# A two-layer graph network: the node features are loaded in the second block instead of the first, in three parts

### Which function is being tuned?

```python
h = jnp.maximum(_layernorm(x), 0.0)
# layer 0: graph attention
h = h @ W
raw = leaky_relu((h @ a_src)[src] + (h @ a_dst)[dst], 0.2)
alpha = segment_softmax(raw, dst)              # over the edges of a receiver
x = x + elu(segment_sum(h[src] * alpha[:, None], dst) + bias0)
h = jnp.maximum(_layernorm(x), 0.0)
# layer 1: mean over the edges of a sender
a = edge_weight * (concatenate([h[src], h[dst]], -1) @ weight)
x = x + segment_sum(a, src) / maximum(counts, 1) + bias1
```

### What was edited?

The features' transfers leave the first block. The preparation of the edges gets a program for ScalarE that issues three: blocks 0 to 27 (`X_FIRST` is 28), blocks 28 to 96, and the 84 rows of the last block. The first counts on `s_x`, the other two, with the zeroing of the last block, on `s_xrest`. The node stage waits for `s_x` before its first round and for `s_xrest` ahead of its loop, whose first turn normalizes the second round and sums the third.

```diff
+X_FIRST = 4 * CB
...
-        s_xz = sem("x_padding_zeroed")
+        s_xrest = sem("x_padding_zeroed_and_rest_of_x_loaded")
...  first block
-            @block.scalar
-            def _(act):
-
-                act.wait_ge(s_xz, 1)
-                act.dma_start(x_sb[:, 0:NB - 1, :],
-                              x[0:(NB - 1) * P, :].rearrange("(b p) f -> p b f", p=P)).then_inc(s_x, 16)
-                act.dma_start(x_sb[0:N - (NB - 1) * P, NB - 1, :], x[(NB - 1) * P:N, :]).then_inc(s_x, 16)
-
             @block.vector
             def _(dve):
-                dve.memset(x_sb[:, NB - 1, :], 0.0).then_inc(s_xz, 1)
+                dve.memset(x_sb[:, NB - 1, :], 0.0).then_inc(s_xrest, 1)
...  preparation of the edges
+            @block.scalar
+            def _(act):
+
+                whole = NB - 1
+                act.dma_start(x_sb[:, 0:X_FIRST, :],
+                              x[0:X_FIRST * P, :].rearrange("(b p) f -> p b f", p=P)).then_inc(s_x, 16)
+                act.dma_start(x_sb[:, X_FIRST:whole, :],
+                              x[X_FIRST * P:whole * P, :].rearrange("(b p) f -> p b f", p=P)).then_inc(s_xrest, 16)
+                act.dma_start(x_sb[0:N - whole * P, whole, :], x[whole * P:N, :]).then_inc(s_xrest, 16)
...  node stage
-                dve.wait_ge(s_x, 32)
+                dve.wait_ge(s_x, 16)
...
                 norm_sums(dve, 0, rows(0), t, s)
                 norm_vector(dve, 0, rows(0), t, s, None, lambda: norm_sums(dve, 1, rows(1), t, s))
+                dve.wait_ge(s_xrest, 33)
                 with dve.Fori(0, NC // 2 - 2) as i:
```

### What does the profiler show before the change?

How to read it: one execution, slowest core, us unless ns; L and a number is a source line. 1 busy time by engine, 2 the same in 40 slices (tenths; PEclk the granted TensorE clock), 3 DMA queues, 4 the chain that set the end, 5 groups by cost and what they waited for, 6 DMA issues and landing times. The chain is left out here.

```text
span 4902.0 us, 99734 instructions
## 1 busy us (share of the span) xinstructions
PE 2541.9 (52%) x20884; PEld 2413.5 (49%) x20884; DVE 3052.0 (62%) x11650; ACT 2060.2 (42%) x6402; POOL 3233.1 (66%) x3179
## 2 busy tenths in 40 slices
PE   2556656565655555533223333544436664765655
PEld 2446656555655545533113333544436664665655
DVE  4786665656677777865777663655536664443436
ACT  1209888888956556656342121222212222221201
POOL 0357777777777777773137777777777777777722
PEclk8777777777777777855556656777767887887977
DMA  5354444444434444321136556877755554765644
GB/s 153 107 142 105 120 121 123 123 121 122 113 111 122 122 119 126 105 57 23 38 111 201 179 180 193 270 235 252 240 174 175 172 175 128 205 200 151 190 140 129
DMA packets 460212, 719.83 MB, mean 147 GB/s; under 512 B 77847, under 2 KB 223763, under 8 KB 459758
## 3 DMA queue, kind: packets, MB, share of 16 engines
q1 hardware_dynamic: 284364, 357.15, 26.5%
q0 software_dynamic: 100480, 208.40, 14.9%
q10 hardware_dynamic: 74962, 149.74, 8.8%
HBM read 438.41 MB, written 278.98 MB: 146 GB/s over the span
## 5 line engine op out<-in xcount | busy, mean ns | idle before, releaser
L1867 POOL DMA_INDIRECT slots<-val,idx x1568 | 1626.0, 1037 | 516.8 <-issue 467.6
L832 POOL DMA_INDIRECT gath<-h_table,stage x1568 | 1514.4, 966 | 563.5 <-issue 457.0
L1817 ACT ACTIVATE val<-ps_val,w_lo 128x128 f32<-128x128 f32 x1568 | 432.3, 378 | 1672.0 <-PE ps_val L1748 1598.5
L1236 PE MATMUL ps_w<-spread,gath 128*128 128x128 f32 x3136 | 631.8, 384 | 500.6 <-ACT spread L1158 436.4
L1236 PEld LDWEIGHTS ps_w<-spread,gath 128*128 128x128 f32 x3136 | 589.0, 289 | 524.3 <-issue 523.2
L1222 PE MATMUL ps_pick<-tab,onehot 128*128 128x98 bf16 x9408 | 592.1, 232 | 274.2 <-DVE picked L877 245.8
L1222 PEld LDWEIGHTS ps_pick<-tab,onehot 128*128 128x128 bf16 x9408 | 557.9, 113 | 305.2 <-issue 297.4
L1748 PE MATMUL ps_val<-win,pick 128*128 128x128 f32 x3136 | 509.9, 331 | 323.7 <-DVE pick L1633 318.5
L1748 PEld LDWEIGHTS ps_val<-win,pick 128*128 128x128 f32 x3136 | 491.5, 247 | 336.4 <-issue 336.3
L1158 ACT ACTIVATE spread<-spread,alpha,neg_alpha 128x128 f32<-128x128 f32 x1568 | 624.3, 480 | 25.3
L1758 PE MATMUL ps_red<-back,hi_src 128*128 128x130 f32 x1836 | 333.9, 351 | 455.3 <-DVE hi_src L1648 364.7
(11 more groups left out here) (283 smaller groups left out, 2825.4 us busy)
## 6 DMA issues: line engine op xcount, KB each, us to landing
lo_rows<-lo_src_flat SPq DMA_DIRECT2D x196, 256.0 KB
lo_rows<-lo_dst_flat SPq DMA_DIRECT2D x196, 256.0 KB
drow<-dst_flat SPq DMA_DIRECT2D x196, 256.0 KB, 4.7
slots<-zero_rows ACTq DMA_DIRECT2D x40, 1048.0 KB
back<-slots SPq DMA_DIRECT2D x99, 393.0 KB
slots<-zero_rows ACTq DMA_DIRECT2D x45, 786.0 KB
back<-slots SPq DMA_DIRECT2D x98, 327.5 KB
slots<-zero_rows ACTq DMA_DIRECT2D x13, 2096.0 KB
```

Source lines behind the costliest of these rows:

```text
L832: pool.indirect_dma_start(gath[:, s, j, :], None, h_table, bass.IndirectOffsetOnAxis(ap=stage[s][:, j:j + 1], axis=0)).then_inc(s_gath[s], 16)
L1236: mm = pe.matmul(ps_w[q][:, 0:W], gath[:, s % RING, j, :], spread[:, q * GT + j, :], start=(j == 0), stop=(j == GT - 1))
L1817: cp = act.activation(val[:, slot, 0:D], ps_val[q][h][:, j, :], ACT.Copy, scale=w_lo[:, bass.ds((first + i * QV) * GT + h * HG + j, 1), 0])
L1867: pool.indirect_dma_start(slots[p], bass.IndirectOffsetOnAxis(ap=idx[q][:, tile:tile + 1], axis=0), val[:, q * GT + tile, :], None).then_i ...
```

### What were the times without the change?

| | |
|---|---|
| median of 3 runs | 4905.48 us (4899.39 to 4918.38) |
| profiled execution, its time | 4904.44 us |
| profiled execution, span of the trace | 4902.0 us |
| POOL busy | 3233.1 us (66%) |
| DVE busy | 3052.0 us (62%) |
| PE busy | 2541.9 us (52%) |
| ACT busy | 2060.2 us (42%) |
| first instruction of the preparation of the edges | 53.74 us |
| first reading of the features by DVE | 86.08 us |

### What was expected?

The kernel's first 85 us were taken as bound by transfers, with all engines meeting after every block. A gain of 24.5 - 12 = 12.5 us takes 4905.5 to 4893 us, between 4874 and 4909.

### Did it help?

Change in run time: -0.21%.

| | before | after |
|---|---|---|
| median of 20 runs each | 4908.69 us | 4898.41 us |
| lowest to highest | 4899.39 to 4918.38 us | 4889.95 to 4905.73 us |
| profiled execution, its time (span) | 4904.44 us (4902.0) | 4898.81 us (4896.0) |
| first issue of the preparation | 53.74 us | 35.06 us |
| its last store issued | 80.04 us | 76.75 us |

The ratio is 0.9979, with a 95% interval of 0.9973 to 0.9986: 10.3 us faster, between 6.9 and 13.3. The forecast was 12.5 us, to 4893 us.

A forecast was written before the change was run, and what follows sets the result against it.

The forecast's parts named there:

- The first block would end earlier, near 27 us instead of 51.5, a gain of 24.5 us.: First block: without the features' transfers 14.6 us of transfers are left, so it ends near 27 us; 24.5 us gained.
- The preparation would take 12 us more.: Preparation of the edges: carrying 19.1 + 27.6 = 46.7 us of transfers, it takes 45 us instead of 33 us.
- DVE's chain would stretch less, and ScalarE's held issue would set the block's end.: Preparation: DVE's chain stretches less than the transfers; ScalarE's held issue keeps the block open until nearly all features are in.
- The mechanism that the prediction named: Preparation: ScalarE cannot leave the block while its issue is held, as it was for 49.47 us before.
- Waiting later for the rest of the features would save little.: Node stage: the later wait saves little, because the preparation ends only when nearly all features are in.
- Nothing behind the node stage changes.: Stages after the node stage: no change in time claimed.
- The first term: First block: 24.5 us gained by its ending near 27 us instead of 51.5 us.
- the second: Preparation of the edges: 12 us lost, as it takes 45 us instead of 33 us.

### Why was the prediction right about the time, with one step of it wrong?

The main cause of the measured 10.3 us is a difference of two larger terms. Taking the features' 6.4 MB out of the first block let the second one, the preparation of the edges, start at 35.1 and 33.2 us in two traces, instead of 53.7, 57.4 and 53.0 us in three traces with the features in the first block: 20.6 us earlier on the average. Putting them into the preparation lengthened it, up to the first reading of the features, from 32.3 to 47.8 us, because its own loads then shared the DMA engines with the features: 15.5 us given back. With only 0.9 MB of the features moved in, it took 34.9 us. The two terms leave some 5 us in the traces; the end of this part returns to the rest.

- **The first block would end earlier, near 27 us instead of 51.5, a gain of 24.5 us.** The direction was right and the size too large. The work of the transfers that stay was counted well: 14.6 us of all DMA engines forecast, 0.43 of 33.5 us or 14.4 us measured. But from 15 to 33 us, while the copies of tiny elements ran, the DMA engines were only 28% busy, and SyncE's issues were held 10.87 and 11.49 us even without the features. The estimate allowed too little for that end of the block. It also named ScalarE's held issue as what ends the block. That holds for the last 1.8 us alone: SyncE's own small copies were done at 49.9 us before the change and at 32.8 us with it, and this is where the gain is.
- **The preparation would take 12 us more.** Measured 15.5 us. The direction was right, the size a little small. The transfers in it were less work than the 46.7 us forecast, 0.91 of 46.0 us or 41.9 us, and the block was longer all the same, since the loads that DVE waits for came late.
- **DVE's chain would stretch less, and ScalarE's held issue would set the block's end.** This is the step that failed. The last issue for the features was free at 67.0 us, and the last store of the block was issued only at 76.75 us. DVE had waited 11.44 us for the receivers' rows (2.11 before) and TensorE 11.34 us for the weights' load, which landed after 27.2 us instead of 8.7. With the features issued only after the edges' loads had landed, and their last 84 rows first, the receivers' rows cost DVE a wait of 1.57 us again, the first reading came at 72.3 us, and the kernel took 4891.0 us; that is 17.8 us under the kernel before (10 to 22 by the interval), against the change's 10.3 (6.9 to 13.3). So the waits were crowding. The mechanism that the prediction named exists, but it set the end only in a variant of that kernel: with the issue for the 84 rows last again, it was free at 73.6 us and SyncE stood 4.3 us at the end of the block for the other engines. That the forecast length of the block was nearly met, by another mechanism, is luck.
- **Waiting later for the rest of the features would save little.** Right. With the load split into the three issues and both waits changed, but the transfers left in the first block, the kernel took 4908.8 us against 4909.8 (ratio 0.9997, 0.9987 to 1.0007), and in the changed kernel the features' queue was empty by 72 us, before the first reading at 82.9.
- **Nothing behind the node stage changes.** No trace shows that anything there does. From the first reading to the end it is 4815.9 and 4814.2 us before, 4813.1 and 4822.2 after.

The sum came close, 12.5 us forecast and 10.3 measured, and much of that is luck. The first term was too large by some 4 to 6 us and the second too small by 3.5, and both errors make the forecast gain too large: from the measured terms it is 20.6 - 15.5 = 5.1 us. The medians differ by 5 us more than that, which no term of the forecast stands for.

The Trainium skill, "DMA: Bandwidth & Descriptors", section "Queues, rings and completion order", says that each DMA engine takes turns between the queues that have work, a packet at a time, and that SyncE's and ScalarE's queues lie on the same 16 engines. The trace agrees that both queues move data side by side. These are the rows of the changed kernel from 45 to 55 us and then from 55 to 65 us, q1 being SyncE's queue and q10 ScalarE's (columns: packets, MB, share of 16 engines):

```profile
q1 hardware_dynamic: 1436, 1.82, 57.4%
q10 hardware_dynamic: 719, 1.44, 50.5%
```

```profile
q10 hardware_dynamic: 1047, 2.14, 75.8%
q1 hardware_dynamic: 1037, 0.89, 31.1%
```

In the second stretch the two queues move about as many packets each, as turns would give, and the features, with larger packets, take 75.8% of the engines against 31.1%; in the first the shares are nearly equal, with twice as many packets on SyncE's queue. A separate queue gave the features their own issuing engine, not their own bandwidth. In these stretches the critical loads' queue had 31.1 to 57.4% of the engines' time, and the loads of the receivers' rows and the weights landed after 14.5 and 27.2 us instead of 6.1 and 8.7.

What stays open: the openings of the traces, up to the first reading of the features, differ by 5.4 us on the average (87.2 us in three traces with the features in the first block, 81.8 us in two of the changed kernel), the medians by 10.3, at least 6.9. It is alike with only 14 of the 98 blocks of features loaded: the first reading is 19.6 us earlier than 87.2 and the total 23.7 us lower. The traced executions themselves differ less than the medians, 4906.7 us for those three and 4902.2 us for those two on the average, or 4.5 us, which is about what their openings differ by. So no stage behind the opening shows a gain in the traces, and the executions that were traced may not be typical ones. The first block varies by 4 us and the rest of the kernel by 9 us from execution to execution, and a few traces can't say whether the remaining 5 us (10.3 - 5.4; 1.5 to 8 by the interval) are the chance of which executions were traced or lie in a stage.

### What carries over to other kernels?

Moving a load from one block to the next moves its contention too: look at what the receiving block waits for, and let the moved load start only when that block's own critical loads have landed. Here this order is worth 7 us more than the move alone, by the medians, and the first reading comes 8 to 11 us sooner; the intervals of the two ratios, 0.9955 to 0.9979 and 0.9973 to 0.9986, still meet at their ends. Between blocks that end with a meeting of all engines, look also at the issuing engine: its last issue, held behind a long transfer, can be what the others wait for. Issuing the small piece first took that wait from 4.3 to 0.2 us here. And before a price is put on a held issue, look when the other queue is done: in the first block it was only 1.8 us sooner.

### What did the runs show of the hardware?

An issue was held far beyond its own size when a large transfer stood before it on the same queue. The 42 KB of the last 84 rows, issued behind 4.5 MB, was held 23.68 us; issued ahead of it, it took 0.66 us, and the large issue behind it 5.16 us.

Two of the edges' copies repeat one element of 4 bytes 704 times (2.8 KB each). The issue behind each of them was held 13.7 to 19.8 us with the features in the first block, and still 8.1 to 13.0 us without. The block takes 33 us though its DMA engines are busy for 0.43 of it. No run leaves these copies out, so that they are what holds the issues is read from the order of the issues and not shown.
